# Key and value mixes of one chunk taken over by TensorE with row-scaled weights

## The diff under test

With `xk = before + dm * m`, the product of the weights with `xk` equals the product of the weights with `before`, plus the product of the weights scaled row by row by `m` with `dm`. For chunk 1 TensorE now sums both in one bank, for the keys and for the values, and VectorE no longer mixes them. GpSimd makes the two scaled copies of the weights in tiles that stand unused until later. TensorE's key product of chunk 1 comes ahead of `embed_mean(1)`; `warm_wkv` has two products instead of nine, and `warm_mix` with its seven is gone. ScalarE takes out the keys of chunk 1 earlier in its list and `hmean_out(1)` later, and its second layer norm waits for the products that read `hn`. The vectors' transfer is issued by GpSimd, ahead of most of its constants; the mean of the bias is computed at k = 2 of the first embedding instead of k = 5; and VectorE builds `wseg` ahead of `embed(0, ...)`.

```diff
@@ -20,11 +20,11 @@
 PATCH = 3 * 16 * 16
 PK = PATCH // P
 WARM = 7
-WARM_WKV = 9
-WARM_MIX = 7
+WARM_WKV = 2
 WARM3 = 3
 WARM4, WARM5, WARM6 = 3, (6, 5, 2), 6
 PIECES = 6
+MIXED = 4 * 2
 CH = 2
 CI = IMGS // CH
 CT = NT // CH
@@ -161,6 +161,8 @@
         x_lo = sb("x_lo", P, CH, FB, CT, dtype=fp16)
         wtok_mean = ffn_lo[:, 0, :].bitcast(fp32).rearrange("p (k n) -> p k n", k=PK)
         hmean = x_lo[:, :, :, :].rearrange("p c b t -> p (c b t)").bitcast(fp32).rearrange("p (c t) -> p c t", c=CH)
+        wk_mixed, wv_mixed = (t[:, :, :, :].rearrange("p c b t -> p (c b t)")[:, 0:2 * FB * D].bitcast(fp32)
+                              .rearrange("p (k n) -> p k n", k=FB) for t in (x_q, x_hi))
         mx = sb("mx", P, 5, FK)
         mx1 = sb("mx1", P, 5)
         spill = sb("spill", P, P)
@@ -180,6 +182,7 @@
 
         zeroed, const_ready, ident_ready = sem("zeroed"), sem("const_ready"), sem("ident_ready")
         wneg_ready, wseg_ready, floor_ready = sem("wneg_ready"), sem("wseg_ready"), sem("floor_ready")
+        wk_mixed_ready, wv_mixed_ready = sem("wk_mixed_ready"), sem("wv_mixed_ready")
         wo_sum_ready, wo_shift_ready = sem("wo_sum_ready"), sem("wo_shift_ready")
         wtok_sum_ready, wtok_ready, wtok_mean_ready = sem("wtok_sum_ready"), sem("wtok_ready"), sem("wtok_mean_ready")
         tok_mean_done, tok_mean_ready, tok_c_ready = sem("tok_mean_done"), sem("tok_mean_ready"), sem("tok_c_ready")
@@ -252,6 +255,9 @@
 
         def bank(n, count=1):
             return ps[:, n, 0:CT] if count == 1 else ps[:, n:n + count, 0:CT]
+
+        def runs(ap):
+            return ap.rearrange("p (i t) -> p i t", t=TOK)
 
         def twice(ap):
             return ap.unsqueeze(1).to_broadcast([P, FB, CT])
@@ -300,8 +306,9 @@
 
         @block.gpsimd
         def _(pool):
+            pool.memset(mean_w[:, :], 1.0 / D).then_inc(const_ready, 1)
+            pool.dma_start(vecs[:, :, :], vecs_d).then_inc(dma["in_vecs"], 16)
             pool.memset(ident[:, :], 0.0).then_inc(zeroed, 1)
-            pool.memset(mean_w[:, :], 1.0 / D).then_inc(const_ready, 1)
             pool.memset(eps1[:, :], LN_EPS).then_inc(const_ready, 1)
             pool.memset(eps2[:, :], LN_EPS * LN_EPS).then_inc(const_ready, 1)
             pool.wait_ge(zeroed, 1)
@@ -313,6 +320,15 @@
             pool.memset(ev[:, :, :, 0:1], 0.0).then_inc(const_ready, 1)
             pool.memset(wseg[:, :, :, 0:1], NEG).then_inc(const_ready, 1)
 
+            pool.wait_ge(dma["in_vecs"], 16)
+            pool.wait_ge(dma["in_wk"], 16)
+            for k in range(FB):
+                pool.tensor_scalar(wk_mixed[:, k, :], wk[:, k, :], tmk[:, k:k + 1], 0.0, ALU.mult, ALU.add)\
+                    .then_inc(wk_mixed_ready, 1)
+            pool.wait_ge(dma["in_wv"], 16)
+            for k in range(FB):
+                pool.tensor_scalar(wv_mixed[:, k, :], wv[:, k, :], tmv[:, k:k + 1], 0.0, ALU.mult, ALU.add)\
+                    .then_inc(wv_mixed_ready, 1)
             pool.wait_ge(floor_ready, 1)
             for c in range(CH):
                 pool.wait_ge(kp_ready, c + 1)
@@ -377,7 +393,6 @@
         def _(act):
             for j in range(PIECES):
                 act.dma_start(patches[:, 0, j, :], patches_d[:, 0, j, :]).then_inc(dma["in_patch0_%d" % j], 16)
-            act.dma_start(vecs[:, :, :], vecs_d).then_inc(dma["in_vecs"], 16)
             act.preload_act_table_set("natural_log_exp_and_others")
             act.wait_ge(const_ready, 3)
             for k in range(PK):
@@ -428,7 +443,9 @@
             def affine(n, c):
                 act.wait_ge(norm_ready, CH * n + c + 1)
                 if n == 1:
-                    act.wait_ge(mix_ready, 3 * FB * (c + 1))
+                    act.wait_ge(mix_ready, (3 * FB, MIXED)[c])
+                    act.wait_ge(k_done, c + 1)
+                    act.wait_ge(v_done, c + 1)
                 w, o = ((ln1_w, ln1_b), (ln2_w, ln2_b))[n]
                 for b in range(FB):
                     act.activation(now(hn, c, b), imgs(tmp if n == 0 else xv, c, b), ACT.Identity,
@@ -534,10 +551,10 @@
             joint_log(0)
             soft_neg(0)
             hmean_out(0)
-            hmean_out(1)
+            key_out(1)
             sigmoid_out(0, 0)
             centre_out()
-            key_out(1)
+            hmean_out(1)
             square(1, 0)
             rstd(1, 0)
             affine(1, 0)
@@ -896,10 +913,6 @@
                 centre_weights(j)
             centre_bias()
             dve.wait_ge(tok_c_ready, 1)
-            dve.wait_ge(sq_half_ready, 1)
-            embed(0, 0)
-            dve.wait_ge(sq_ready, 1)
-            embed(0, 1)
             dve.wait_ge(const_ready, 8)
             dve.tensor_scalar(floor[:, :], first, 0.0, None, ALU.min).then_inc(floor_ready, 1)
             dve.wait_ge(floor_ready, 1)
@@ -912,6 +925,10 @@
                 dve.tensor_scalar(wseg[:, b, :, 1:TP], wseg[:, b, :, 1:TP], wneg[:, b:b + 1], None, ALU.add)\
                     .then_inc(wseg_ready, 1)
             dve.wait_ge(wseg_ready, 1 + FB)
+            dve.wait_ge(sq_half_ready, 1)
+            embed(0, 0)
+            dve.wait_ge(sq_ready, 1)
+            embed(0, 1)
             normalise(0, 0)
             block_maxima(0)
             shift(0, 0)
@@ -930,10 +947,8 @@
             arrival(0)
             joint(0)
             value_state(0)
-            mix(0, 1, 0)
             logsig(0, 0)
             numerator(0)
-            mix(0, 1, 1)
             rwkv(0)
             mix(0, 1, 2)
             maxima(1)
@@ -1142,7 +1157,7 @@
 
             def embed_first():
                 for k in range(PK):
-                    if k == 5:
+                    if k == 2:
                         bias_mean()
                     pe.wait_ge(wtok_ready, k + 1)
                     pe.wait_ge(dma["in_patch0_%d" % k], 16)
@@ -1172,24 +1187,40 @@
                     last = product(bank(banks[c] + m), w, src, m, c, FB)
                 last.then_inc(done, 1)
 
+            def mixed_product(w, w_mixed, ready, b):
+                for m in range(FB):
+                    for k in range(FB):
+                        pe.matmul(runs(bank(b + m)), w[:, k, m * P:(m + 1) * P], before(hn, 1, k),
+                                  start=(k == 0), stop=False)
+                pe.wait_ge(ready, FB)
+                pe.wait_ge(dm_ready, CH)
+                for m in range(FB):
+                    for k in range(FB):
+                        last = pe.matmul(bank(b + m), w_mixed[:, k, m * P:(m + 1) * P], dm[:, 1, k, :],
+                                         start=False, stop=(k == FB - 1))
+                return last
+
             def key_head(c):
                 if c == 0:
                     pe.wait_ge(dma["in_wk"], 16)
                     pe.wait_ge(sq_ready, 1)
                     pe.wait_ge(h_dve_ready, FB)
+                    pe.wait_ge(mix_ready, FB)
+                    project(wk, xk, KB, k_done, c)
                 else:
                     pe.wait_ge(ln_ready, 2 * CH)
-                pe.wait_ge(mix_ready, 3 * FB * c + FB)
-                project(wk, xk, KB, k_done, c)
+                    pe.wait_ge(hn_ready, FB * CH)
+                    mixed_product(wk, wk_mixed, wk_mixed_ready, KB[1]).then_inc(k_done, 1)
 
             def value_head(c):
                 if c == 0:
                     pe.wait_ge(dma["in_wv"], 16)
                     pe.wait_ge(h_ready, FB)
+                    pe.wait_ge(mix_ready, 2 * FB)
+                    project(wv, xv, VB, v_done, c)
                 else:
                     pe.wait_ge(hmean_ready, CH)
-                pe.wait_ge(mix_ready, 3 * FB * c + 2 * FB)
-                project(wv, xv, VB, v_done, c)
+                    mixed_product(wv, wv_mixed, wv_mixed_ready, VB[1]).then_inc(v_done, 1)
 
             def receptance_head(c, m):
                 if c == 0:
@@ -1197,7 +1228,7 @@
                     pe.wait_ge(tok_mean_ready, 1)
                 else:
                     pe.wait_ge(v_ready, 1)
-                pe.wait_ge(mix_ready, 3 * FB * (c + 1))
+                pe.wait_ge(mix_ready, (3 * FB, MIXED)[c])
                 product(bank(RB[c] + m), wr, xr, m, c, FB).then_inc(r_done, 1)
 
             def weights(g0, g1):
@@ -1233,11 +1264,7 @@
 
             def warm_wkv():
                 pe.wait_ge(den_ready, 1)
-                warm(WARM_WKV, 6)
-
-            def warm_mix():
-                pe.wait_ge(dev_ready, 1)
-                warm(WARM_MIX, 4)
+                warm(WARM_WKV, 2)
 
             def half_mean(dst, src, c, b):
                 return pe.matmul(dst, mean_w[:, :], src[:, c, b, :], start=(b == 0),
@@ -1281,14 +1308,14 @@
                     pe.wait_ge(dma["in_wrec"], 16)
                 else:
                     pe.wait_ge(ln_ready, 3 * CH)
-                pe.wait_ge(mix_ready, 3 * FB * CH + 2 * FB * c + FB)
+                pe.wait_ge(mix_ready, MIXED + 2 * FB * c + FB)
                 project(wrec, xr, RECB, rec_done, c)
 
```

(5 more changed lines are left out.)

## The computation

```python
h = layer_norm(x, ln1_w, ln1_b)
hh = time_shift(h)                          # the token before, zero at the first
xk = h * att_tmk + hh * (1 - att_tmk)
xv = h * att_tmv + hh * (1 - att_tmv)
xr = h * att_tmr + hh * (1 - att_tmr)
k = xk @ Wk.T
v = xv @ Wv.T
sr = jax.nn.sigmoid(xr @ Wr.T)
rwkv = sr * wkv(time_decay, time_first, k, v)
x = x + rwkv @ Wo.T
```

## Where the time went without the edit

| what | value |
|---|---|
| median of 3 runs | 145.1 us (144.69 to 145.25) |
| profiled execution's own time / its span | 144.58 us / 142.5 us |
| mean granted TensorE clock | 0.976 |
| PE, DVE, ACT, POOL busy | 127.5, 121.0, 89.2, 23.4 us |
| chain that ended last | PE 52%, DVE 33%, ACT 6%, issue 6% |
| vectors' transfer, issue to landing | 5.1 us, ScalarE's queue |

### Profiler output for the unedited kernel

The page is one execution under the profiler, slowest core; times in us unless marked ns, Lnnn a source line. Parts: engine busy times, 40 slices in busy tenths (PEclk is TensorE's granted clock), DMA queues, the critical chain, the costliest instruction groups (busy, mean ns, idle before and its releaser), DMA issues.

```text
span 142.5 us, 1989 instructions
## 1 busy us (share of the span) xinstructions
PE 127.5 (89%) x675; PEld 100.1 (70%) x675; DVE 121.0 (85%) x226; ACT 89.2 (63%) x173; POOL 23.4 (16%) x48
## 2 busy tenths in 40 slices
PE   6999989999698999999999999899999833968992
PEld 6777767787576777777777776687777623856770
DVE  0766988999999999689999987997767999899943
ACT  0636435977248859780479208966759999798610
POOL 3000000000100000000000000010028969983000
PEclk9999999999999999999999999999999995599999
DMA  4999996000000000000000000000000000000004
GB/s 140 322 368 416 427 419 253 0 0 2 0 0 2 0 0 5 0 0 0 0 0 0 5 0 0 0 0 2 5 0 0 0 0 2 0 5 0 0 0 166
DMA packets 4041, 9.04 MB, mean 63 GB/s; under 512 B 576, under 2 KB 2624, under 8 KB 3776
## 3 DMA queue, kind: packets, MB, share of 16 engines
q1 hardware_dynamic: 3024, 8.03, 14.7%
q10 hardware_dynamic: 1008, 0.90, 2.0%
HBM read 8.34 MB, written 0.59 MB: 63 GB/s over the span
## 4 chain that ended last, share of the span: by engine, by line
PE 52%; DVE 33%; ACT 6%; issue 6%; POOL 0%; DVEq 0%; ACTq 0%; POOLq 0%
PE ps L1124 17%; PE ps L1309 11%; PE ps L1150 4%; DVE arena L1043 3%; PE ps L1442 3%; DVE mx L1050 3%; PE ps L1232 3%; DVE bmax L668 2%; PE ps L1391 2%; PE ps L1386 2%; PE ps L1387 2%; DVE ffn_lo L714 1%; PE ps L1243 1%; DVE arena L788 1%; PE ps L1265 1%
## 5 line engine op out<-in xcount | busy, mean ns | idle before, releaser
L1232 PE MATMUL ps<-mean_w 128*128 128x128 f32 x96 | 16.1, 329 | 4.9 <-DVE mx L1050 3.3
L1232 PEld LDWEIGHTS ps<-mean_w 128*128 128x128 f32 x96 | 15.0, 239 | 5.9 <-DVE mx L1050 3.5
L1124 PE MATMUL ps<-xk,wkey 128*128 128x288 f32 x64 | 16.1, 407 | 0.0
L1309 PE MATMUL ps<-front,wval 128*128 128x288 f32 x64 | 16.0, 406 | 0.0
L1124 PEld LDWEIGHTS ps<-xk,wkey 128*128 128x128 f32 x64 | 12.1, 190 | 3.6 <-issue 0.4
L1309 PEld LDWEIGHTS ps<-front,wval 128*128 128x128 f32 x64 | 12.2, 190 | 3.4
L614 ACT ACTIVATE arena<-ps,wrow 128x288 f32<-128x288 f32 x24 | 11.4, 506 | 4.0 <-PE ps L1391 4.0
L1386 PE MATMUL ps<-x_hi,ffn_hi 128*128 128x288 f16 x48 | 12.7, 286 | 0.0
L1387 PE MATMUL ps<-x_hi,ffn_lo 128*128 128x288 f16 x48 | 12.7, 286 | 0.0
L512 ACT ACTIVATE front<-ps 128x288 f32<-128x288 f32 x16 | 6.6, 410 | 8.8 <-PE ps L1124 8.6
L1391 PE MATMUL ps<-x_lo,ffn_hi 128*128 128x288 f16 x48 | 9.8, 286 | 0.0
(11 more groups left out here) (182 smaller groups left out, 319.5 us busy)
## 6 DMA issues: line engine op xcount, KB each, us to landing
wkey<-wkey_dram SPq DMA_DIRECT2D x1, 1024.0 KB, 10.1
wval<-wval_dram SPq DMA_DIRECT2D x1, 1024.0 KB, 12.1
front<-patches_dram ACTq DMA_DIRECT2D x6, 144.0 KB, 4.5
front<-patches_dram SPq DMA_DIRECT2D x1, 864.0 KB, 6.1
front<-wtok_dram SPq DMA_DIRECT2D x6, 128.0 KB, 4.0
ffn_raw<-wgate_dram SPq DMA_DIRECT2D x1, 768.0 KB, 7.9
ffn_raw<-wup_dram SPq DMA_DIRECT2D x1, 768.0 KB, 13.3
ffn_raw<-wdown_dram SPq DMA_DIRECT2D x1, 768.0 KB, 14.7
```

What stands on the lines that cost most here:

```text
L1124: last = pe.matmul(dst, w[:, k, m * P:(m + 1) * P], src[:, c, k, :], start=(k == 0), stop=(k == blocks - 1))
L1232: pe.matmul(ps[:, b, 0:P], mean_w[:, :], mean_w[:, :], start=True, stop=True)
L1309: last = pe.matmul(bank(VALB[c] + m), wval[:, k, m * P:(m + 1) * P], hidden[:, k, c * CT:(c + 1) * CT], start=(k == 0), stop=(k == HK - 1))
```

## Timing with the edit

Change in run time: -0.95%.

The changed kernel takes 143.69 us (143.24 to 143.96, 5 runs) against 145.1 us before (144.69 to 145.27, 5 runs): 1.4 us less, ratio 0.9905 with a 95% interval of 0.9878 to 0.9932. In a later comparison it took 143.60 us against 145.15 us (ratio 0.9891, 0.9858 to 0.9924). The profiled execution took 143.79 us. Every ratio here leaves out executions that took over 1.5% longer than the fastest of the same kernel.

The account below looks back on a forecast made before the run. VectorE's chain was taken to bound the kernel until receptance(0) at 46.23, with TensorE gapless behind it. receptance(0) 0.7 us early, the start's 0.5 us included; 145.1 less 0.7 to 1.0 us gave 144.2 us, range 143.0 to 145.4.

Parts of the forecast that it names:

- VectorE's time, as the forecast had it: Between value_state(0) and rwkv(0): VectorE drops the mixes xk and xv of chunk 1, about 1.9 us.
- First wrong term, TensorE's doubled products: Ahead of wkv_out(0): TensorE can't follow VectorE; mixed key product 4.35 us, so wkv_out(0) at 35.7, only 1.2 us early.
- Second wrong term, a loss of 0.5 us behind that: Ahead of receptance(0): value product grows 2.2 us, warming loses 1.72 us; some 0.5 us lost, receptance(0) near 45.5.
- Third wrong term, the start: Ahead of the first key product: moving the bias mean and building wseg earlier brings that product 0.5 us earlier.
- The strongest way to the other side: At k = 2: vectors land late by GpSimd's queue, TensorE stands, 146.0 us; slower by over 0.5% had chance 0.16.
- GpSimd's scalings: On GpSimd: eight scalings, falling in a stretch where it is idle.

## Review

### Why the prediction came out right, with three terms wrong

Three instants tell the story: the first key product (TensorE's product with `wk` for chunk 0), wkv_out(0) (its product with `wo`) and receptance(0) (its product with `wrec`). From receptance(0) on TensorE works for 12 us without a gap.

**Main cause: VectorE's time, as the forecast had it, but not at the size it had.** Between the first key product and receptance(0), VectorE's chain set the time before the change, and the two mixes of chunk 1 stood in it. With them gone that distance is 26.19 us instead of 27.64, 1.45 us less, and the kernel 1.4 us faster. With the two mixes alone put back, as work nobody reads, the distance was 27.65 us and the kernel took 144.97 us against 145.08 us for the one before. That kernel kept TensorE's and ScalarE's changed order, the doubled products and the few warming products, so it is VectorE's time that was worth something there. The mixes' own rows add up to 1.86 us (0.92 and 0.94), but a row overlaps the next one: without them the next instruction follows 0.76 us sooner at the first place (1.38 us behind the start of the one ahead instead of 2.14) and 0.75 us sooner at the second (0.79 instead of 1.54). Nearly all of that, 1.45 us, arrives. The forecast named the same chain and the same two mixes, but of its 0.7 to 1.0 us it gave 0.5 us to the start, and left the middle only 0.2 us at receptance(0). That its total came near is partly luck.

**First wrong term, TensorE's doubled products: too dear by 0.5 us.** The forecast had TensorE, not VectorE, set the pace after the change, and wkv_out(0) only 0.8 us nearer to the first key product. It came 1.37 us nearer (17.01 us behind it instead of 18.38). What failed is the sum of TensorE's records: it counted 2.18 us for each group of eight. A group's row runs to the end of its last record, while the next group has already begun: in the changed kernel the mixed key product starts at 28.66 and the next group at 32.54, 3.88 us for sixteen records, not 4.35. The same holds for the embedding mean, 2.91 us (32.54 to 35.45) where 3.0 us were taken. The starts of successive groups are what adds up. That TensorE nearly fills its time was right: the product that feeds wkv_out(0), VectorE's `rwkv`, ends at 35.63 and wkv_out(0) starts at 35.89, so TensorE is 0.26 us behind there, and nothing downstream was later for it.

**Second wrong term, a loss of 0.5 us behind that: it didn't come.** The forecast charged the larger value product, less the warming taken out behind it, to receptance(0). It left out that in the kernel before TensorE had waited 0.66 us for VectorE ahead of receptance(0), which covers it. In the changed kernel the value product takes 3.88 us (39.77 to 43.65), and one group later TensorE still waits 0.28 us for VectorE. VectorE's chain through the residual, the second layer norm and the mix for receptance(0) decides, and it carried its 1.45 us through.

**Taking out the warming was a condition, not the gain.** This was only implied in the forecast's sum. With nine and seven warming products in place again in the changed kernel it took 146.17 us against 145.08 us before, slower than the kernel the change began with: TensorE started receptance(0) at 47.91 instead of 45.07, with no wait for VectorE left. Taken out of the kernel before, they brought no gain that can be told from noise (ratio 0.9991, 0.9949 to 1.0032, by the five lower of ten executions; the median of all ten was 146.35 us against 145.08), since behind them TensorE waited for VectorE in any case, 1.48 us ahead of wkv_out(0) and 0.66 us ahead of receptance(0). Without them it only waited longer, 1.44 us ahead of the key product of chunk 1 and 2.22 us ahead of receptance(0).

**Third wrong term, the start.** The forecast took 0.5 us off the start, 0.34 us for the bias mean and most of 0.34 us for `wseg`. The bias mean lies ahead of the first chunk's tokens at k = 2 as at k = 5, and TensorE issues its records back to back in both; moving it removes nothing. The second 0.34 us, a piece of "issue" in the chain of the kernel before, was mostly the rest of the exponential itself: that instruction ran 0.68 us from 13.60, to 14.28, and the normalise started at 14.37, so at most 0.09 us were a wait for `wseg`. In the changed profile the first key product was 0.29 us later than before, at 18.88 instead of 18.59; the last section shows that this start varies by more than that from one execution to the next. With the start changed alone the kernel took 144.63 us against 145.08 us, ratio 0.9979 (0.9957 to 1.0001). What the start is worth stays open between nothing and 0.6 us; the change without it still took 143.92 us against 145.15 us.

**The strongest way to the other side didn't happen.** The vectors land 3.3 us after their issue at about 1.3 us, so near 4.6 us, ahead of the bias mean at 7.18. And GpSimd's scalings, four and not eight as the forecast had it, take 1.9 us from 12.08 on, long before their first use at 30.60.

The errors had opposite signs: 0.5 us too much for the start, against 0.5 us too much for TensorE and 0.5 us for a loss that didn't come. One of the latter two cancelled the first, and what is left is the 0.5 us between the 144.2 us forecast and the 143.69 us measured. The gain of 1.4 us is more than the 0.7 to 1.0 us of the forecast's own sum.

### What to carry to other kernels

Where one engine's chain ends last and another waits for it behind filler work, exact arithmetic can be moved over as linear algebra: the elementwise mix becomes a second set of products. Here that cost 3.88 us more of TensorE (sixteen more records) for 1.45 us of the chain, and still paid. Budget the receiving engine by the starts of successive groups, count the waits it already has, and take out its filler in the same change: the filler taken out alone gained nothing, and the products moved over with the filler kept lost 1.1 us. Where two kernels' profiles start at different times, compare the distance between two events behind the start, not their absolute times.

### What the runs showed of the hardware

**The start varies from one execution to the next by about a microsecond.** Three executions with the old start, the chain at the first embedding products (start, length, what): of the kernel before, of the one without warming, and of the changed one without its start.

```profile
4.48 5.28 PE ps L1150 x20
```

```profile
4.49 6.41 PE ps L1150 x20
```

```profile
4.49 6.26 PE ps L1165 x20
```

The same twenty records, in the same order and begun within 0.01 us, take 5.28, 6.41 or 6.26 us. In each of the two longer ones four of the first gaps between records are 0.48 us, in the short one none, and the later ones come 0.24 us apart in all three. By these gaps TensorE is at its lower level, 1.2 GHz, for longer. The windows print a granted clock of 1.00 for this stretch, but the trace holds no clock record before 4.99, 7.26 and 7.00 us, and those are the instants at which the gaps shorten. Records of the same shape came 0.48 us apart as well from 48.6 to 51.5 us in the kernel before without its warming, where the clock was granted at half. The changed kernel's first profile took 7.10 us from the first embedding record to the first of chunk 1 (4.41 to 11.51), against 6.71 us before (4.48 to 11.19), for the same records, its first eight taking 2.77 us. The Trainium skill's page "TensorE: Matmul & The Clock Gate", in the section on the clock gate (Part 1), says that the number of slow matmuls at the beginning is run-variable, 6, 11 or 14 for one kernel, and advises against fitting to one count. These traces agree: four gaps of 0.48 us, four, and none. A start is thus not judged from a single profile.

A second thing varies there: the patches of chunk 1 took 6.1 to 6.7 us to land in the three profiles with the old start and 6.1 to 6.8 us in the five with the new. In the changed kernel's second profile TensorE went over to the full pace early and then had to wait for them, as the chain that ended last shows:

```profile
4.44 6.85 DMA front<-patches_dram
```

So its first key product, at 18.95, was no earlier either: in that execution this transfer was the next limit.

**Where warming products cost nothing in time, taking them out alone can cost the clock.** In the one profiled execution of the kernel before without them, TensorE was busy for 1.78 of the 4 us from 44 to 48 us and waited the other 2.22 for VectorE, and from 48 to 52 us the granted clock was 0.57; from receptance(0) to the end the span was 1.4 us longer than in the kernel before (97.7 instead of 96.3), which had kept 1.00. Five of its ten executions took 146.49 us or more, and four under 145 us, so the fall does not seem to come every time; only one was profiled. With the doubled products in their place, the changed kernel kept 1.00 there, in both of its profiles; the first:

```profile
44.00:48.00 4.00, 3.72 (x15) 2.39 (x14) 4.00 (x7) 3.55 (x7) 0.00 (x0) 1.00 0.01 2
48.00:52.00 4.00, 4.00 (x18) 3.13 (x17) 3.78 (x6) 2.68 (x6) 0.00 (x0) 1.00 0.00 0
```

Useful products do the warming's work here. None of the changed kernel's eleven timed executions was over 143.96 us.

**The late fall of the clock.** Around 118 us TensorE stands waiting for VectorE's maxima, 3.3 us in the kernel before and 3.8 us in the changed one's first profile, and the granted clock falls to 0.50. In that profile it still stood at 0.50 over 124 to 127 us, where the kernel before had 0.92 and the changed kernel's second profile 1.00. VectorE's last joining of maxima starts at 126.61 us there, 1.11 us ahead of its like in the kernel before (127.72), and the reciprocal that follows at 127.92, only 0.86 us ahead (128.78). From the one to the other are 1.31 us, against 1.06 us in the kernel before and in the second profile of the changed one. So its span shows 0.9 us of gain where receptance(0) shows 1.16, mostly by this longer stretch at the lower level.
